# Batched 64-token attention on eight cores: scores on four row groups in four banks, with keys, queries and weighted sums sharing two banks

## The chip, the cores and the metric

The kernel runs on the 8 cores of one Trainium2 chip. Each core has its own 64 of the 512 sequences and runs the same program; the cores exchange nothing. The metric is the device time of the slowest core in microseconds, as the median of several executions.

## What is computed

For every sequence of 64 tokens and each of 8 heads of width 32: queries, keys and values by projection, scores, softmax over the keys, the weighted sum of the values, then a residual projection and a relu.

```python
def _L0_rec_ref(x, W_Q, W_K, W_V, W_res):      # x (512, 64, 128); W_Q, W_K, W_V (8, 128, 32)
    Q = jnp.einsum('bnd,hdk->bhnk', x, W_Q)
    K = jnp.einsum('bnd,hdk->bhnk', x, W_K)
    V = jnp.einsum('bnd,hdk->bhnk', x, W_V)
    scores = jnp.einsum('bhnk,bhmk->bhnm', Q, K) * SCALE
    attn = jax.nn.softmax(scores, axis=-1)
    ctx = jnp.einsum('bhnm,bhmk->bhnk', attn, V)
    ctx = ctx.transpose(0, 2, 1, 3).reshape(x.shape[0], x.shape[1], H * ATT)
    return jax.nn.relu(ctx + x @ W_res)        # W_res (128, 256)
```

## The kernel before, in words

A core has 4096 tokens, held in a transposed array (128 features by 4096 tokens). A tile is 128 tokens, that is two sequences; a **pair** is two tiles, 256 tokens; there are 16 pairs, numbered q = 0 to 15 (LAST = 15). Features of the heads are cut in two chunks of 128 rows, and a chunk holds four heads of 32 rows each: these four sets of 32 partitions are the **row groups** g = 0 to 3 of the scores' matmuls.

Every engine runs a queue written out by hand, in 17 steps (s = 0 to 16); engines meet at semaphores alone. What belongs to one pair is spread over six steps:

- `round_x` and `rest_x` split the tokens into a rounded part x_hi and a rest x_lo, and a projection is three matmuls (`three_products`: w_lo x_hi, w_hi x_lo, w_hi x_hi).
- PE projects keys and queries for a **group** of two pairs at a time, 512 columns to a matmul: the keys of a group in an even step, its queries in the following odd one, both into `kq_banks` (2 PSUM banks). ACT copies them to `kT` and `qT` (`copy_group_keys`, `copy_group_queries`).
- Step s: `first_scores` multiplies queries and keys on row groups 0 and 2, `second_scores` on row groups 1 and 3. Each half writes the same two `score_banks`, so the second half waits for the end of the first (`half_scored`). A matmul here uses 32 rows and 64 columns of the array. In the trace each float32 matmul shows as two records with a weight load each, 64 records for a pair.
- DVE takes the row maxima, subtracts them (`shift`) and turns 32 by 32 blocks (`turn_blocks`); ACT takes the exponential one step later; SP and POOL then move the blocks to `probs_t` by 16 small DMAs for two pairs (`move_blocks`).
- `project_vr` (step q + 1) projects values and the residual into `vr_banks`; ACT copies them a step later (`copy_vr`).
- `attend` (step q + 5, LAG = 5) multiplies the moved blocks with the values into `ctx_banks`; its last column is the softmax's sum. DVE inverts and scales (`context`), POOL adds the residual, ACT applies the relu (`finish`), SP stores.

Eight PSUM banks are in use: two each for keys and queries, scores, values with residual, and weighted sums. A PE step in the middle is attend(s - 5), the two halves of scores(s), keys or queries of a group, project_vr(s - 1). The last two pairs are transposed by PE instead of by DMA, and the last steps stand in an order of their own. PE, ACT, DVE and POOL wait where the next instruction's semaphore is not there, and all that stands behind it in the queue waits as well.

## Time and profile before

| | |
|---|---|
| median of 2 runs | 106.81 us (106.72 and 106.9) |
| the profiled execution's own time | 106.95 us |
| its span, slowest core (core 0) | 105.1 us; cores 102.5 to 105.1 us |
| mean granted TensorE clock of the cores | 0.981 to 0.990 |
| busy, PE matmul | 93.8 us (89% of the span) |
| busy, DVE | 80.5 us (77%) |
| busy, ACT | 75.7 us (72%) |
| busy, POOL | 65.0 us (62%) |

The span runs from the first to the last instruction of the slowest core; 1.85 us of the profiled execution lie outside it. Busy shares are means over the start, the middle and the tail, which have different limits. A PE record includes the time for which the matmul is in the pipeline, so records overlap, and the distance from one start to the next tells what an operation costs PE.

### The profile page before, as it was taken

The page shows a single profiled execution, that of the slowest core. Times are in us where ns is not written, and L with a number is a line of the kernel's source. Part 1 is how long each engine was busy: PE and PEld are TensorE (multiplying, and loading weights), DVE is VectorE, ACT ScalarE, POOL GpSimd, SP SyncE. Part 2 cuts the span into 40 slices and gives each one's busy share as a digit, 9 for nine tenths or more (in the row PEclk, how much of TensorE's full clock was granted, in tenths as well). Part 3 has the DMA queues.
Part 4 walks back from the last instruction along what each step waited for, and adds up shares of the span by engine and source line. Part 5 has one row for each costly group of instructions (what it writes and reads, how often), then busy time and mean ns, then how long its engine had stood idle before and what let it go on. Part 6 is the DMA issues. An engine that isn't in the chain of part 4 may idle for free.

```text
span 105.1 us, 4994 instructions; the slowest of 8 cores (102.5 to 105.1 us)
## 1 busy us (share of the span) xinstructions
PE 93.8 (89%) x2218; PEld 73.2 (70%) x2219; DVE 80.5 (77%) x103; ACT 75.7 (72%) x134; POOL 65.0 (62%) x106
## 2 busy tenths in 40 slices
PE   5998999899999999999999999999999999978500
PEld 2376766778777878787878777777787877876400
DVE  1542999998898998989898989888989753691960
ACT  4113574979898688888888888889797986967220
POOL 7002997679249939972898189906980596524810
PEclk9999999999999999999999999999999999999985
DMA  1789410037306611954096408631775067324453
GB/s 46 203 222 301 192 41 0 6 76 232 98 0 188 188 36 26 287 172 131 8 277 197 128 12 246 207 110 48 214 236 156 6 187 238 109 88 128 161 195 113
DMA packets 10021, 14.48 MB, mean 138 GB/s; under 512 B 2192, under 2 KB 6800, under 8 KB 9872
## 3 DMA queue, kind: packets, MB, share of 16 engines
q1 hardware_dynamic: 7920, 10.23, 30.4%
q0 software_dynamic: 1792, 3.67, 12.9%
q8 instruction: 17, 0.28, 1.2%
q10 hardware_dynamic: 288, 0.26, 0.7%
q14 instruction: 4, 0.03, 0.1%
HBM read 2.62 MB, written 4.19 MB: 65 GB/s over the span
## 4 chain that ended last, share of the span: by engine, by line
PE 79%; DVE 14%; issue 2%; ACT 1%
PE kq_banks L304 22%; PE score_banks L360 19%; PE vr_banks L304 19%; PE ctx_banks L426 13%; PE ctx_banks L434 4%; DVE row_max L603 3%; DVE x_hi L671 2%; DVE shifted L612 2%; PE kq_banks L426 1%; DVE turned L627 1%; DVE shifted L618 1%; PE score_banks L403 1%; PE score_banks L426 1%; DVE context_sb L651 1%; DVE out_sb L661 1%
## 5 line engine op out<-in xcount | busy, mean ns | idle before, releaser
L188 POOL DMA_DIRECT2D probs_t<-probs x56 | 27.8, 504 | 2.4 <-ACT probs L524 2.4
L269 POOL TENSOR_TENSOR out_sb<-res_sb,context_sb 128x512 f32<-128x512 f32 x15 | 19.3, 1286 | 15.0 <-DVE context_sb L638 15.0
L511 ACT ACTIVATE v_blocks<-vr_banks 64x256 f32<-64x256 f32 x60 | 23.0, 384 | 5.2 <-PE vr_banks L304 4.7
L603 DVE TENSOR_REDUCE row_max<-score_banks 128x16 f32<-128x1024 f32 x16 | 19.6, 1223 | 7.9 <-PE score_banks L360 7.5
L360 PE MATMUL score_banks<-kT,qT 32*64 32x64 f32 x1024 | 22.2, 223 | 2.0 <-DVE shifted L612 0.5
L360 PEld LDWEIGHTS score_banks<-kT,qT 32*64 32x64 f32 x1024 | 17.8, 132 | 7.4 <-PE score_banks L360 3.4
L252 POOL TENSOR_TENSOR x_lo<-x_in,x_hi 128x256 fp32r<-128x256 f32 x15 | 10.9, 734 | 16.4 <-DVE x_hi L671 9.3
L627 DVE STREAM_TRANSPOSE turned<-shifted 128x1024 f32<-128x1024 f32 x14 | 17.4, 1246 | 0.5
L612 DVE TENSOR_TENSOR shifted<-score_banks,row_max 128x1024 f32<-128x1024 f32 x14 | 17.1, 1224 | 0.5
L426 PEld LDWEIGHTS ctx_banks<-v_blocks,probs_t 128*32 128x32 f32 (+1 forms) x864 | 13.7, 111 | 4.5 <-issue 3.9
L426 PE MATMUL ctx_banks<-v_blocks,probs_t 128*32 128x66 f32 (+1 forms) x864 | 15.9, 222 | 0.2 <-ACT v_blocks L511 0.2
L524 ACT ACTIVATE probs<-turned 128x1024 f32<-128x1024 f32 x14 | 14.7, 1051 | 0.0
L304 PE MATMUL kq_banks<-x_hi,w_lo 128*128 128x512 f32 (+1 forms) x32 | 14.3, 447 | 0.2 <-POOL x_lo L252 0.2
L304 PE MATMUL kq_banks<-x_lo,w_hi 128*128 128x512 f32 (+1 forms) x32 | 12.6, 394 | 0.0
L304 PE MATMUL kq_banks<-x_hi,w_hi 128*128 128x512 f32 (+1 forms) x32 | 12.3, 384 | 0.0
L304 PE MATMUL vr_banks<-w_lo,x_hi 128*128 128x512 f32 x30 | 12.0, 398 | 0.0
L304 PE MATMUL vr_banks<-w_hi,x_lo 128*128 128x512 f32 x30 | 11.7, 390 | 0.0
L304 PE MATMUL vr_banks<-w_hi,x_hi 128*128 128x512 f32 x30 | 11.7, 389 | 0.0
L539 ACT ACTIVATE out_sb<-out_sb 128x512 f32<-128x512 f32 x15 | 9.4, 625 | 2.9 <-POOL out_sb L269 2.9
L638 DVE TENSOR_TENSOR context_sb<-ctx_banks,inv_sum 128x512 f32<-128x512 f32 x14 | 9.7, 692 | 0.5
L493 ACT ACTIVATE qT<-kq_banks 128x1024 f32<-128x1024 f32 x7 | 7.2, 1027 | 3.6 <-PE kq_banks L304 3.6
L489 ACT ACTIVATE kT<-kq_banks 128x1024 f32<-128x1024 f32 x7 | 7.2, 1027 | 3.4 <-PE kq_banks L304 3.4
(62 smaller groups left out, 103.7 us busy)
## 6 DMA issues: line engine op xcount, KB each, us to landing
out<-out_sb SPq DMA_DIRECT2D x15, 256.0 KB, 2.5
probs_t<-probs SPq DMA_DIRECT2D x56, 64.0 KB, 2.9
probs_t<-probs POOLq DMA_DIRECT2D x56, 64.0 KB
x_in<-x_t SPq DMA_DIRECT2D x1, 1024.0 KB, 11.5
x_in<-x_t SPq DMA_DIRECT2D x1, 512.0 KB, 9.1
w_in<-w_t SPq DMA_DIRECT2D x2, 128.0 KB, 3.0
x_in<-x_t SPq DMA_DIRECT2D x1, 256.0 KB, 7.9
w_in<-w_t SPq DMA_DIRECT2D x1, 256.0 KB, 8.3
```

The source lines that it names most:

```text
L188: eng.dma_start(probs_t[g % P_RING][to:to + BLOCK, n, :, :, :].rearrange("p u hp k -> p (u hp k)"), probs[g % 2][BLOCK * n:BLOCK * n + BLO ...
L252: nc.gpsimd.tensor_tensor(x_lo[:, c], x_in[:, c], x_hi[:, c].bitcast(fp32), ALU.subtract).then_inc(x_split, 1)
L269: nc.gpsimd.tensor_tensor(out_sb[i][:, u, :], res_sb[q % R_RING][:, :, :], context_sb[q % C_RING][:, :, :], ALU.add).then_inc(added, 1)
L304: last = nc.tensor.matmul(psum, stationary, moving, start=(n == 0), stop=(n == 2))
L360: last = nc.tensor.matmul(score[j][N * b:N * b + N, u, 2 * c + i, :], qT[q // 2 % 2][rows, c, tok], kT[q // 2 % 2][rows, c, tok], start=Tr ...
L426: last = nc.tensor.matmul(ctx_of(q)[to, u].rearrange("p (j hp) e -> p j hp e", j=2)[:, :, hp, :], stationary, v_blocks[q % V_RING][:, u, n ...
L511: last = nc.scalar.activation(v_blocks[q % V_RING][64 * j:64 * j + 64, :, b, :, j, 0:ATT], v[:, :, j, :, :], ACT.Copy)
L524: nc.scalar.activation(probs[q // 2 % 2][:, :, u, :].rearrange("p c u k -> p c (u k)"), turned[q % 2][:, :, :], ACT.Exp, scale=SCALE).then ...
L603: nc.vector.tensor_reduce(out=row_max[q % 2][:, :], in_=score_banks[:, :].rearrange("p (h k) -> p h k", k=N), axis=AX.X, op=ALU.max).then_ ...
L612: last = nc.vector.tensor_tensor(shifted[q % 2][:, :].rearrange("p (kh h k) -> p h kh k", kh=2, h=2 * H), score_banks[:, :].rearrange("p ( ...
L627: nc.vector.transpose(turned[q % 2][:, :, :].rearrange("p c q -> p (c q)"), shifted[q % 2][:, :]).then_inc(turns_made, 1)
L638: nc.vector.tensor_tensor(context_sb[q % C_RING][:, :, :].rearrange("p u (h k) -> p u h k", h=H), ctx_of(q)[:, :, :, 0:ATT], inv_sum[q % 2 ...
```

## The change

Scores: all four row groups are issued one after another without the wait between halves, each row group into a bank of its own; `score_banks` has four banks instead of two, and each bank holds four blocks of 64 keys with gaps of 64 columns between them. Every reader of the scores (maxima, shift, the transposes of the tail, attend) has its index order changed accordingly.

Banks: `kq_banks` and `ctx_banks` become one pair, `kc_banks`. Keys and queries are projected for one pair at a time (12 matmuls of 256 columns in each step, one bank for keys and one for queries), and are copied by ACT in two instructions of 512 columns. Since the weighted sums of attend(s - 5) use the same two banks, project_keys(s + 1) waits for DVE to have scaled them (`scaled`), and the next attend waits for ACT's copy of the queries (`queries_copied`).

Start: POOL's `rest_x(3)` goes behind the preparation of the weights and constants, DVE rounds one pair instead of two in step 0, ACT's `round_x(1)` goes ahead of the first copy of queries and `round_x(3)` behind the second. Tail: exp(13) goes ahead of copy_vr(12), POOL's last moves go ahead of its addition, project_vr(14) and (15) come later, both transposes stand together behind attend(11), and the last two relus go from DVE to ACT. SP's stores go one step later in its queue.

```diff
-    CTX_PAIRS = {q + LAG: [q] for q in range(PAIRS - 6)}
-    CTX_PAIRS.update({LAST: [LAST - 5, LAST - 4], LAST + 1: [LAST - 3, LAST - 2, LAST - 1, LAST]})
+    CTX_PAIRS = {q + LAG: [q] for q in range(PAIRS - LAG)}
+    CTX_PAIRS[LAST + 1] = list(range(LAST - 4, PAIRS))
...
-        kq_banks = bank("kq_banks", 2)
-        score_banks = bank("score_banks", 2)
+        score_banks = bank("score_banks", 4)
         vr_banks = bank("vr_banks", 2)
-        ctx_banks = bank("ctx_banks", 2)
+        kc_banks = bank("kc_banks", 2)
+        blocks_of_64 = score_banks[:, :].rearrange("p (s o k) -> p s o k", o=2, k=N)
+        score = blocks_of_64[:, :, 0, :]
...
             def project_keys(q):
...
+                if q == 2:
+                    pe.wait_ge(first_keys_copied, 1)
+                    pe.wait_ge(queries_copied, 1)
+                elif q > LAG:
+                    pe.wait_ge(scaled, q - LAG)
+                elif q > 2:
+                    pe.wait_ge(queries_copied, q)
...
+            def scores(q):
+                pe.wait_ge(queries_copied, q + 1)
...
+                    pe.wait_ge(scores_shifted, q)
+                for c in range(CHUNKS):
+                    for u in range(2):
+                        for b in range(TB):
+                            for g in range(4):
+                                rows = slice(ATT * g, ATT * g + ATT)
...
+                                last = nc.tensor.matmul(score[N * b:N * b + N, 4 * g + 2 * u + c, :],
...
             def attend(q):
...
+                if q <= LAST - LAG:
+                    pe.wait_ge(queries_copied, q + LAG + 1)
...
             def step(s):          # PE
                 if s < LAST:
                     if s >= LAG:
                         attend(s - LAG)
-                    first_scores(s)
-                    second_scores(s)
+                    scores(s)
...
+                    project_keys(s + 1)
+                    project_queries(s + 1)
...
+                        project_vr(s - 1)
...
             def step(s):          # ACT
+                if s == LAST - 1:
+                    exp(s - 1)
                 if s >= 2:
                     copy_vr(s - 2)
...
+                if 1 <= s < LAST:
+                    copy_keys(s + 1)
+                    copy_queries(s + 1)
```

How the order moves on **PE**, in one step of the middle (an arrow points from what is read to what is written, and the shape is the output's). Before, from an attend to the first matmul of the next keys:

```order
L426 MATMUL ctx_banks<-v_blocks,probs_t 32x2x33 [waits scaled,vr_copied]
L426 MATMUL ctx_banks<-v_blocks,probs_t 32x2x33 x31
L360 MATMUL score_banks<-kT,qT 64x64 [waits scores_shifted,queries_copied]
L360 MATMUL score_banks<-kT,qT 64x64 x15
L360 MATMUL score_banks<-kT,qT 64x64 [waits half_scored]
L360 MATMUL score_banks<-kT,qT 64x64 x15
L304 MATMUL kq_banks<-x_hi,w_lo 128x512 [waits queries_copied,x_split]
```

And now, the same place:

```order
L394 MATMUL kc_banks<-v_blocks,probs_t 32x2x33 [waits queries_copied,vr_copied]
L394 MATMUL kc_banks<-v_blocks,probs_t 32x2x33 x31
L339 MATMUL score_banks<-kT,qT 64x64 [waits scores_shifted,queries_copied]
L339 MATMUL score_banks<-kT,qT 64x64 x31
L295 MATMUL kc_banks<-x_hi,w_lo 128x256 [waits scaled,x_split]
```

The wait in the middle of the scores is gone, the wait for `scaled` has gone from attend to the keys' projection behind the scores, and attend waits for `queries_copied` instead.

On **ACT**, in one step of the middle, before (the copy of a group's keys or, every other step, its queries ends the step):

```order
L511 ACTIVATE v_blocks<-vr_banks 64x2x4x32 [waits added,attended,vr_projected]
L511 ACTIVATE v_blocks<-vr_banks 64x2x4x32 x3
L515 ACTIVATE res_sb<-vr_banks 128x512
L524 ACTIVATE probs<-turned 128x4x256 [waits turns_made]
L539 ACTIVATE out_sb<-out_sb 128x512 [waits added]
L489 ACTIVATE kT<-kq_banks 128x1024 [waits scored,keys_projected]
```

And now:

```order
L467 ACTIVATE v_blocks<-vr_banks 64x2x4x32 [waits added,attended,vr_projected]
L467 ACTIVATE v_blocks<-vr_banks 64x2x4x32 x3
L471 ACTIVATE res_sb<-vr_banks 128x512
L480 ACTIVATE probs<-turned 128x4x256 [waits turns_made]
L495 ACTIVATE out_sb<-out_sb 128x512 [waits added]
L445 ACTIVATE kT<-kc_banks 128x512 [waits scored,keys_projected]
L449 ACTIVATE qT<-kc_banks 128x512 [waits queries_projected]
```

One copy of 1024 columns has become two copies of 512, for keys and for queries of the same pair, at the end of ACT's step.

On **PE** in the tail, before, from attend(11) to the last transposes:

```order
L426 MATMUL ctx_banks<-v_blocks,probs_t 32x2x33 [waits scaled,vr_copied]
L426 MATMUL ctx_banks<-v_blocks,probs_t 32x2x33 x31
L360 MATMUL score_banks<-kT,qT 64x64 [waits half_scored]
L360 MATMUL score_banks<-kT,qT 64x64 x15
L403 MATMUL kq_banks<-identity,shifted 128x128 [waits constants,vr_copied,scores_shifted]
L403 MATMUL kq_banks<-identity,shifted 128x128 x7
L426 MATMUL ctx_banks<-v_blocks,probs_t 32x2x33 [waits pool_moved0,scaled,moved0,vr_copied]
L426 MATMUL ctx_banks<-v_blocks,probs_t 32x2x33 x31
L403 MATMUL score_banks<-identity,shifted 128x128 [waits scores_shifted]
L403 MATMUL score_banks<-identity,shifted 128x128 x7
```

And now, from attend(11) to the projection of values 15:

```order
L394 MATMUL kc_banks<-v_blocks,probs_t 32x2x33 [waits scaled,vr_copied]
L394 MATMUL kc_banks<-v_blocks,probs_t 32x2x33 x31
L364 MATMUL score_banks<-identity,shifted 128x128 [waits constants,scores_shifted]
L364 MATMUL score_banks<-identity,shifted 128x128 x15
L394 MATMUL kc_banks<-v_blocks,probs_t 32x2x33 [waits pool_moved0,scaled,moved0,vr_copied]
L394 MATMUL kc_banks<-v_blocks,probs_t 32x2x33 x31
L295 MATMUL vr_banks<-w_lo,x_hi 128x512 [waits vr_copied]
```

The second half of the last scores has left this place (all of them now stand ahead of values 14 and attend(11)), the sixteen transposes stand in one block, and values 15, which were projected before attend(11), follow attend(12).

## Rows read from the trace of the kernel before

**Rows 1.** The page's first line.

```profile
span 105.1 us, 4994 instructions; the slowest of 8 cores (102.5 to 105.1 us)
```

**Rows 2.** Timeline, PE, one middle step: start, length (us), engine, line, operation.

```profile
52.74 1.14 PE L426 MATMUL ctx_banks<-v_blocks,probs_t 128*32 128x66 f32 x64
53.81 1.48 PE L360 MATMUL score_banks<-kT,qT 32*64 32x64 f32 x64
54.59 0.56 PEld L360 LDWEIGHTS score_banks<-kT,qT 32*64 32x64 f32 x32 [0.23 <-PE score_banks L360]
55.21 0.19 PEld L304 LDWEIGHTS kq_banks<-x_hi,w_lo 128*128 128x128 f32 x1
...
56.71 0.39 PE L304 MATMUL vr_banks<-w_lo,x_hi 128*128 128x512 f32 x1
...
58.16 1.14 PE L426 MATMUL ctx_banks<-v_blocks,probs_t 128*32 128x66 f32 x64
```

**Rows 3.** Timeline, DVE, the same step.

```profile
53.62 0.30 DVE L671 CAST x_hi<-x_in 128x256 fp32r<-128x256 f32 x1
53.95 0.26 DVE L632 RECIPROCAL inv_sum<-ctx_banks 128x16 f32<-128x16 f32 x1
54.24 0.69 DVE L638 TENSOR_TENSOR context_sb<-ctx_banks,inv_sum 128x512 f32<-128x512 f32 x1
55.35 1.22 DVE L603 TENSOR_REDUCE row_max<-score_banks 128x16 f32<-128x1024 f32 x1 [0.42 <-PE score_banks L360]
56.61 1.22 DVE L612 TENSOR_TENSOR shifted<-score_banks,row_max 128x1024 f32<-128x1024 f32 x1
57.87 1.25 DVE L627 STREAM_TRANSPOSE turned<-shifted 128x1024 f32<-128x1024 f32 x1
```

**Rows 4.** Timeline, ACT, the same step.

```profile
52.85 1.57 ACT L511 ACTIVATE v_blocks<-vr_banks 64x256 f32<-64x256 f32 x4 [0.33 <-PE vr_banks L304]
54.43 0.60 ACT L515 ACTIVATE res_sb<-vr_banks 128x512 f32<-128x512 f32 x1
54.93 1.05 ACT L524 ACTIVATE probs<-turned 128x1024 f32<-128x1024 f32 x1
55.87 0.62 ACT L539 ACTIVATE out_sb<-out_sb 128x512 f32<-128x512 f32 x1
56.91 1.03 ACT L493 ACTIVATE qT<-kq_banks 128x1024 f32<-128x1024 f32 x1 [0.41 <-PE kq_banks L304]
```

**Rows 5.** Timeline, PE, start: 12 matmuls of 256 columns, first, second, next operation.

```profile
9.77 0.47 PE L304 MATMUL vr_banks<-x_hi,w_lo 128*128 128x256 f32 x1
10.08 0.28 PE L304 MATMUL vr_banks<-x_lo,w_hi 128*128 128x256 f32 x1
...
11.49 0.50 PE L304 MATMUL kq_banks<-x_hi,w_lo 128*128 128x512 f32 x1
```

**Rows 6.** Timeline, start: DVE's shift(1) and the scores' weight load behind it.

```profile
16.66 1.22 DVE L612 TENSOR_TENSOR shifted<-score_banks,row_max 128x1024 f32<-128x1024 f32 x1
...
18.00 0.58 PEld L360 LDWEIGHTS score_banks<-kT,qT 32*64 32x64 f32 x32 [0.87 <-ACT qT L493]
```

**Rows 7.** Timeline, start: POOL's rests of pairs 2 and 3; ACT's copy_vr(0); attend(0).

```profile
10.01 1.43 POOL L252 TENSOR_TENSOR x_lo<-x_in,x_hi 128x256 fp32r<-128x256 f32 x2 [0.99 <-ACT x_hi L497]
...
17.59 1.56 ACT L511 ACTIVATE v_blocks<-vr_banks 64x256 f32<-64x256 f32 x4 [0.36 <-PE vr_banks L304]
...
31.08 1.14 PE L426 MATMUL ctx_banks<-v_blocks,probs_t 128*32 128x66 f32 x64
```

**Rows 8.** Timeline, tail: attend(9), transposes, attend(13) broken off, attend(14), last issue.

```profile
79.83 1.14 PE L426 MATMUL ctx_banks<-v_blocks,probs_t 128*32 128x66 f32 x64
...
90.35 0.86 PEld L403 LDWEIGHTS kq_banks<-identity,shifted 128*128 128x128 f32 x8
...
95.79 0.78 PE L426 MATMUL kq_banks<-v_blocks,probs_t 128*32 128x66 f32 x38 [0.96 <-issue]
...
96.50 1.16 PE L426 MATMUL ctx_banks<-v_blocks,probs_t 128*64 128x66 f32 x32
...
101.72 0.35 ACTq L578 DMA_DIRECT2D out<-out_sb  x1
```

More of the change, by code:

```diff
@@ L203, in step @@
                     move_blocks(sp, (s - 1) // 2, SP_BLOCKS, moved)
-                for q in CTX_PAIRS.get(s, []):
-                    if q < LAST:
-                        store(2 * q, 2, finished, q + 1)
+                for q in CTX_PAIRS.get(s - 1, []):
+                    store(2 * q, 2, finished, q + 1)
             sp.dma_start(w_in[:, 0:F], w_t[:, 0:F]).then_inc(w_loaded[0], 16)
@@ L216, in _ @@
                 step(s)
+            for q in CTX_PAIRS[LAST + 1]:
+                if q < LAST:
+                    store(2 * q, 2, finished, q + 1)
             store(TILES - 2, 1, last_finished, 1)
@@ L429, in attend, with keep_busy @@
                     last.then_inc(attended, 1)
-            def keep_busy(n):
+            def keep_busy(n, banks):
                 for _ in range(n):
-                    nc.tensor.matmul(ctx_banks[:, 0:512], zeros[:, 0:128], zeros[:, :], start=True, stop=True)
+                    nc.tensor.matmul(banks[:, 0:512], zeros[:, 0:128], zeros[:, :], start=True, stop=True)
             def step(s):
@@ L513, in copy_vr @@
                 if q < LAST:
-                    last = nc.scalar.activation(res_sb[q % R_RING][:, :, :], vr_psum(q)[:, :, F:2 * F], ACT.Copy)
+                    last = nc.scalar.activation(res_sb[q % R_RING][:, :, :], vr_psum[:, :, F:2 * F], ACT.Copy)
                 last.then_inc(vr_copied, 1)
@@ L563, in _ @@
             round_x(0)
+            round_x(1)
             copy_queries(0)
-            round_x(1)
             round_x(2)
-            round_x(3)
             copy_keys(1)
             copy_queries(1)
-            copy_group_keys(1)
+            round_x(3)
             for s in range(PAIRS):
                 step(s)
-            finish(LAST - 5)
+            exp_turned_by_pe(LAST - 1)
             exp_turned_by_pe(LAST)
-            for q in (LAST - 4, LAST - 3, LAST - 2, LAST - 1):
+            copy_vr(LAST)
+            for q in (LAST - 5, LAST - 4, LAST - 3, LAST - 2, LAST - 1):
                 finish(q)
+            for u in range(2):
+                finish_last(u)
             act.wait_ge(last_finished, 2)
@@ L613, in shift @@
                         shifted[q % 2][:, :].rearrange("p (kh h k) -> p h kh k", kh=2, h=2 * H),
-                        score_banks[:, :].rearrange("p (h kh k) -> p h kh k", kh=2, h=2 * H), most, ALU.subtract)
+                        score.rearrange("p h (kh k) -> p h kh k", kh=2), most, ALU.subtract)
                 else:
@@ L619, in shift @@
                         shifted[q % 2][:, :].rearrange("p (h j k) -> p j h k", j=2, h=H),
-                        score_banks[:, :].rearrange("p (j h k) -> p j h k", j=2, h=H), most, ALU.subtract)
+                        score.rearrange("p (j h) k -> p j h k", j=2), most, ALU.subtract)
                 last.then_inc(scores_shifted, 1)
@@ L683, in step @@
                     turn_blocks(s)
[L684 to L687 removed]
+                if s + 4 < PAIRS:
+                    round_x(s + 4)
             nc.vector.memset(zeros[:, :], 0.0).then_inc(zeros_set, 1)
@@ L695, in _ @@
                 step(s)
-            for q in (LAST - 3, LAST - 2, LAST - 1):
+            for q in range(LAST - 4, LAST):
                 context(q)
```

180 lines of the change are left out of this document (56 added, 124 removed).

## The prediction

> **What bounds the kernel now.** I read the page's first line for the span [rows 1], then the timeline of one middle step, engine by engine, because the averages mix start, middle and tail. On PE [rows 2] the step goes from attend to attend, 52.74 to 58.16: a period of 5.42 us without a hole except 0.23 us between the halves of the scores. Its parts, start to start, are attend 1.07, scores 1.40 (53.81 to 55.21), keys or queries of a group 1.50 (to 56.71), values 1.45 (to 58.16). So PE bounds the middle. The others are close behind: DVE [rows 3] waits only 0.42 us in the step, so it needs 5.42 - 0.42 = 5.00 us; ACT [rows 4] waits 0.33 and 0.41 us, so it needs 4.68 us. The reader is to see that taking time from PE's step can gain at most 0.42 us before DVE is the bound, and that this is only so if no new wait ties the engines together.
>
> The start (to attend(0) at 31.08) and the tail (from attend(9) at 79.83 to the last issue at 101.72) are costed apart [rows 7, 8]. Between lie nine periods. The sum is made against the profiled execution, 106.95 us: a span of 105.1 us and 1.85 us around it, 0.14 us above the median of 106.81.
>
> **The scores by themselves.** The second half now takes 0.62 us from its first load to the next operation, for 32 records on four tiles of the array (two row groups, two column halves) [rows 2]. With four row groups each tile has as many records in all as in one half now, so 0.62 us is the lower end for all 64 records; less is excluded, since a tile still takes its records one after another. The upper end is 2 x 0.62 = 1.24 us, if eight tiles overlap no better than four and only the wait goes. The trace has no eight tiles at once. I take 0.65, nearest to the half, because only the number of tiles changes. PE's own work falls by 0.75 us per step.
>
> The Trainium skill speaks against this gain: "TensorE: Matmul & The Clock Gate", section "Wait — 56ns, not 53.3ns?", has starts of matmuls never closer than about 25 ns. By it 64 records would take an estimated 64 x 25 ns = 1.6 us; the trace disagrees, with 32 records in 0.62 us [rows 2], 19 ns each.
>
> **The middle.** The point is where the saved time goes. keys(s + 1) now write the banks that attend(s - 5) has filled, and must wait until DVE has scaled them. From the start of attend: the reciprocal starts 1.21 us later (52.74 to 53.95) [rows 2, 3], the scaling 0.29 later and takes 0.69 (54.24 to 54.93). DVE's end reaches a PE instruction with two waits 0.12 us later (shift ends at 17.88, load at 18.00) [rows 6]. So the keys start 1.21 + 0.29 + 0.69 + 0.12 = 2.31 us after attend, while PE is through attend and scores at 1.07 + 0.65 = 1.72. PE gets a hole of 0.59 us: most of the saving turns into a wait. The cover for the scores is 2.31 - 1.07 = 1.24 us, so at either end of their cost the period does not change.
>
> Behind the wait: 12 matmuls of 256 columns. At the start they came every 0.128 us once running ((11.49 - 10.08)/11) with 0.31 us to the second; the whole took 1.72 us [rows 5]. There a zero matmul was still in the array ahead of them. For 512 columns six took 1.50 us [rows 2], the same number of columns. I take 1.53, near the row of the middle, with 1.50 and 1.72 as ends. Values stay 1.45. The period is 2.31 + 1.53 + 1.45 = 5.29 us, against 5.42.
>
> Three other loops must fit into 5.29. **ACT:** after the values' end it copies them (1.58), the residual (0.50), exponential (0.94), relu (about 0.55), then two copies of 512 columns instead of one of 1.03; the residual's copy is of that size, 0.60 alone and 0.50 to the next start [rows 4]. From attend's start the queries are copied at 0.11 + 1.58 + 0.50 + 0.94 + 0.55 + 0.50 + 0.60 = 4.78, with the handoff 4.90; the next attend needs them at 5.29, so 0.39 us is left. **DVE:** 5.00 us if the reads of four banks with gaps cost what they cost now. Unknown; the scaling reads in runs with gaps at 0.69/512 = 1.35 ns an element against 1.22/1024 = 1.19 [rows 3], so maxima and shift could cost up to 1.38 each, 5.32 in all, 0.03 beyond the period. A gain is excluded, since the same 1024 elements are read. I take the present value. **Moves:** attend waits for DMAs issued more than two steps earlier; this stays so. SP's stores, one step later in its queue, now stand behind the moves instead of ahead; POOL's queue in the middle is the same. I cost both at nothing; their cover is those two steps.
>
> Nine periods: 9 x (5.29 - 5.42) = -1.2 us. Ends: DVE's 5.00 gives -3.8, 1.72 for the keys and queries gives 5.48 and +0.5.
>
> **The start.** The copy of values 0 waits for POOL's constants and starts at 17.59. POOL now has one rest fewer ahead of them (1.43/2 = 0.72 each) [rows 7], so 16.9. From there ACT paces: values 1.58, residual 0.50, exponential 0.94, keys 0.50, queries 0.50 = 4.02 us per step [rows 4]; there is no relu yet. PE needs 0.65 + 1.53 + 1.45 and handoffs, about 3.7; DVE needs 5.00 less reciprocal and scaling (0.29 + 0.70), 4.0. Three steps lead to the copy of values 3 at 16.9 + 12.06 = 29.0; the queries of pair 5 are copied 0.1 later, and attend(0) starts at about 29.2 instead of 31.08: -1.8 us. Ends: only POOL's 0.7 is gained, or 2.2 if ACT's handoffs vanish in part. round_x(1), now ahead of the first copy of queries, is taken at nothing as long as its load has landed before those queries are projected; if not, the delay is one for the whole start. The rest of pair 3 moves behind the constants and costs PE some tenths ahead of keys(3), under ACT's pace.
>
> **The tail**, from attend(9). exp(13) now stands ahead of copy_vr(12) and waits for DVE's turn of pair 13, which ends 1.21 + 0.99 + 1.26 + 1.26 + 1.25 = 5.97 us after attend(8) [rows 2, 3], 0.7 us after attend(9); then 0.94 + 1.58 + 0.50 + 0.55 + 0.50 + 0.60 bring the last queries at 5.4, so attend(10) is at 5.55. The copy of values 13 comes behind (1.58 + 0.60), and values 14, which need its bank, start at 7.7; attend(11) follows at 9.2. The transposes then find the last shift just done; sixteen at 0.86/8 [rows 8] take 1.75, to about 12.1. attend(12) 1.07, values 15 at 1.55, attend(13) 1.07: attend(14) starts at 15.85. Before it was 96.50 - 79.83 = 16.67, with a pause of 0.96 us inside attend(13) in which PE waited for nothing that shows [rows 8]. From attend(14) to the last issue I keep 101.72 - 96.50 = 5.22; two relus moved to ACT shorten DVE's chain by less than 0.3 and stand behind ACT's other relus. Sum: -0.8 us, with ends -1.1 and +0.15 (the pause returns).
>
> **Sum:** 106.95 - 1.2 - 1.8 - 0.8 = 103.1 us.
>
> **Rivals.**
> - *The period stays where it was.* If the 256-column projection behind a PE hole has the 1.72 us of the start [rows 5], or DVE is late for the reciprocal, the period is 5.48. For it: DVE has only 0.29 us to spare and ACT 0.39, in a loop that now closes through three engines. Against: the start's excess stands in its first matmul, behind zero matmuls. Time: 106.95 + 0.5 - 1.8 - 0.8 = 104.9.
> - *The start does not move.* ACT's first copies now stand behind more rounding, which waits for loads; then only POOL's 0.7 is gained, 104.2, and with the pause in the tail 105.2.
> - *The scores do not shrink:* four row groups overlap no better than two and the phase stays at 1.24 us or more. It is hidden in the middle; at 1.40 the period is 5.45 and PE's step in the start 4.4, above its present pace of about 4.35: 106.95 + 0.3 - 0.7 - 0.8 = 105.8.
> - *Slower:* four row groups into four banks get into each other's way in loading weights, and the phase outgrows its cover of 1.24 us. Every 0.1 us beyond costs 0.1 in nine periods and about as much in the four steps of the start. At 1.40 it is the case above; from about 1.5 the kernel is slower than before; at three halves, 1.9, the period is 5.95, and 106.95 + 9 x 0.53 + 3 x 0.6 - 0.7 = 112.8. Against it: two row groups in two banks now show no such thing [rows 2].
>
> **How the numbers follow.** Two per cent of the median, about what a measurement of this kernel can tell from no change, is 2.14 us: faster means below 104.67. Forecast 0.55, its own range 102.0 to 104.2; period unchanged 0.18 (104.4 to 105.5); start unmoved 0.10 (104.2 to 105.2); scores not shrunk 0.06; slower 0.05; still better, DVE's 5.00 as the period, 0.06 (100.5 to 102). Faster: 0.55 + 0.06 and some 0.04 of the second and third, 0.65; same 0.29; slower 0.06. The range, 101.6 to 105.9, reaches to all cases but the last ones on either side.
>
> **What the profile after would show.** Right: scores of about 0.65 us; the keys' first load waiting some 0.5 us for DVE's scaling in each middle step; a period near 5.3 us with DVE idle under 0.4; attend(0) near 29.2 and attend(9) near 76.9. Wrong: a period under 5.1 (the wait is not there), or one over 5.4 with attend waiting for ACT's queries; a score phase over 1.2; attend(0) after 30.5.

## The result, and the profile after

The changed kernel takes 115.78 us (median of 11 runs, 115.02 to 117.69) against 106.90 us for the kernel before (10 runs): a ratio of 1.084, 95% interval 1.080 to 1.089. It is slower; 103.1 us was forecast. Here and below medians are over all runs, and ratios compare only runs in the faster of two states that executions on eight cores show. The profiled execution took 114.86 us, its cores 107.7 to 113.1 us at granted clocks of 0.933 to 0.979.

The page of the slowest core, core 2, in place of [rows 1]; then busy tenths and granted clock in 40 slices of 2.83 us, and an instruction queue's packets, MB and share:

```profile
span 113.1 us, 5199 instructions; the slowest of 8 cores (107.7 to 113.1 us)
...
PE   5999999998998949979399898989594995999500
...
PEclk9999999999999996799958999999999589999965
...
q8 instruction: 18, 0.29, 1.2%
```

The clock line is what to see first. Before the end it stays at full speed except at three places (6 7, 5 8, 5 8), and PE's own line has low digits just ahead of them (4, 3, 4). So the loss is not spread over all steps: most steps are right and a few are very wrong. A right one, in place of [rows 2], PE from attend to attend (start, length):

```profile
61.60 1.14 PE L394 MATMUL kc_banks<-v_blocks,probs_t 128*32 128x66 f32 x64
62.66 0.91 PE L339 MATMUL score_banks<-kT,qT 32*64 32x64 f32 x64
62.66 0.78 PEld L339 LDWEIGHTS score_banks<-kT,qT 32*64 32x64 f32 x64
...
63.93 0.36 PE L295 MATMUL kc_banks<-x_hi,w_lo 128*128 128x256 f32 x1 [0.35 <-DVE context_sb L600]
...
65.44 0.40 PE L295 MATMUL vr_banks<-w_lo,x_hi 128*128 128x512 f32 x1
...
66.92 0.27 PE L394 MATMUL kc_banks<-v_blocks,probs_t 128*32 128x66 f32 x4
```

DVE in it, in place of [rows 3]:

```profile
63.09 0.69 DVE L600 TENSOR_TENSOR context_sb<-kc_banks,inv_sum 128x512 f32<-128x512 f32 x1
63.70 1.21 DVE L565 TENSOR_REDUCE row_max<-score_banks 128x16 f32<-128x1024 f32 x1
64.95 1.23 DVE L574 TENSOR_TENSOR shifted<-score_banks,row_max 128x1024 f32<-128x1024 f32 x1
```

And ACT's last copy of the step, in place of the last of [rows 4]:

```profile
65.73 0.60 ACT L449 ACTIVATE qT<-kc_banks 128x512 f32<-128x512 f32 x1
```

From attend to attend 66.92 - 61.60 = 5.32 us. The keys wait for the scaling and start 2.33 us after attend; 1.51 later come the values, 1.48 later the next attend. This is the step that was worked out. The queries' copy ends at 66.33, 0.59 us before the attend that waits for it.

A wrong one, the step just before it, on PE and DVE:

```profile
52.99 1.14 PE L394 MATMUL kc_banks<-v_blocks,probs_t 128*32 128x66 f32 x64
54.06 0.45 PE L339 MATMUL score_banks<-kT,qT 32*64 32x64 f32 x20
56.42 0.75 PE L339 MATMUL score_banks<-kT,qT 32*64 32x64 f32 x44 [1.92 <-issue]
57.10 0.58 PE L295 MATMUL kc_banks<-x_hi,w_lo 128*128 128x256 f32 x1
...
57.21 1.22 DVE L565 TENSOR_REDUCE row_max<-score_banks 128x16 f32<-128x1024 f32 x1 [2.03 <-PE score_banks L339]
```

After 20 of 64 records of the scores PE stops for 1.92 us, and "issue" says that it waits for nothing that the profile shows. What follows is slow as well, in the view of busy times by stretch (start and end; us, busy time of PE, PEld, DVE, ACT, POOL, granted clock, DMA share, GB/s), first behind the pause, then in the right step:

```profile
57.10:61.60 4.50, 4.50 (x24) 3.91 (x19) 3.87 (x4) 1.19 (x2) 0.37 (x1) 0.63 0.38 123
...
63.93:66.92 2.99, 2.99 (x18) 2.46 (x19) 2.92 (x3) 2.40 (x4) 2.99 (x5) 1.00 0.23 63
```

The same projections take 4.50 us at a granted clock of 0.63 against 2.99 at 1.00: behind the hole part of the stretch ran at the lower of the two levels, 1.2 GHz. The waits of that core (us in total, times, longest):

```profile
PEld score_banks L339 <- issue: 8.1, 6, 2.1
```

Where the time went on core 2, stage by stage, from the starts of its attends: the start ended at 28.23 (attend(0); forecast 29.2). From attend(0) to attend(9), at 84.10, are 55.87 us against 9 x 5.29 = 47.61 forecast, +8.26; five of the nine periods are 5.30 to 5.33, the other four 8.23, 5.91, 8.61 and 6.54. Their pauses are 1.47 + 0.72 + 1.92 + 0.96 = 5.07. The other 3 us fit the slow clock: it was granted at half from 43.4 to 46.8 and from 57.0 to 60.4 us, and the second of these cost the projections 4.50 - 2.99 = 1.51 us. From attend(9) to attend(14), at 104.03, are 19.93 against 15.85, +4.08, with pauses of 1.69 and 1.23. Then 5.02 to the last issue (5.22), and 4.05 behind it, where [rows 1, 8] have 105.1 - 101.72 = 3.38. Sum: -0.97 + 8.26 + 4.08 - 0.20 + 0.67 = 11.84 us; the span is 113.1 where the forecast meant 103.1 - 1.85 = 101.25.

**The places.** Counted in PE's matmul records from the program's first, the pauses stand behind records 850, 976, 1102 and again 1735, 1862, 1988. All of them but that at 976 stand on all eight cores (0.4 to 2.3 us), that one on five, though the cores reach them up to some microseconds apart. The distance is 126 or 127 records, each with a weight load: some 254 instructions; the two groups lie 633 records apart, five times as far. An instruction queue moved 18 packets of 0.29 MB, 16 KB each; 18 x 256 is 4608, about PE's 2306 matmuls with as many loads, so it is taken as PE's. In the stalled step one packet starts just as PE runs out of work, in the DMA view of 54.2 to 54.4 us (packets, MB, share):

```profile
q8 instruction: 1, 0.02, 29.9%
```

Narrower windows put its start at 54.26; PE's 20 records end at 54.51, and it goes on at 56.42. So a theory: PE's instructions come in blocks of 16 KB, and at certain boundaries, the places between two blocks, the next block comes late. By the Trainium skill, "Runtime: NRT & Kernel Launch", section "Instruction fetch mechanics", the instruction RAM is refilled in blocks of 16 KiB, that is 256 instructions, and the next is fetched while the present one runs; the trace agrees on the size. The page calls the cost of a boundary "mostly hidden"; the trace agrees at most boundaries, as PE's 18 packets go with six pauses, and disagrees at these, with 1.92 us here.

The rival at this point: something in the new scores stops PE (eight tiles at once, or four banks), and the record numbers only mark the same step on each core. What makes some boundaries late and most not was open.

### The profile page after: what moved, and what is told of

The parts are those of the page before. It is cut to its first block, busy times and chain, and to the rows that moved or that the text cites. A ratio compares the mean times of both kernels' runs of the same rounds, so it can differ in the third digit from the quotient of the medians.

```text
span 113.1 us, 5199 instructions; the slowest of 8 cores (107.7 to 113.1 us)
## 1 busy us (share of the span) xinstructions
PE 93.9 (83%) x2306; PEld 76.8 (68%) x2306; DVE 77.1 (68%) x101; ACT 76.9 (68%) x150; POOL 65.1 (58%) x106
## 4 chain that ended last, share of the span: by engine, by line
PE 70%; issue 9%; ACT 9%; DVE 6%; POOLq 1%; POOL 1%; ACTq 0%
PE kc_banks L295 22%; PE vr_banks L295 20%; PE kc_banks L394 13%; PE score_banks L339 7%; DVE context_sb L600 4%; PE score_banks L402 4%; ACT v_blocks L467 3%; PE score_banks L364 2%; ACT probs L480 2%; DVE inv_sum L594 2%; ACT qT L449 1%; PE kc_banks L402 1%; POOLq L51 1%; ACT res_sb L471 1%; PE score_banks L394 1%
## 5 line engine op out<-in xcount | busy, mean ns | idle before, releaser
L258 POOL TENSOR_TENSOR out_sb<-res_sb,context_sb 128x512 f32<-128x512 f32 x15 | 19.2, 1285 | 16.9 <-DVE context_sb L600 16.9
L339 PE MATMUL score_banks<-kT,qT 32*64 32x64 f32 x1024 | 16.1, 232 | 7.6 <-issue 7.0
L295 PE MATMUL kc_banks<-x_hi,w_lo 128*128 128x256 f32 x60 | 20.2, 337 | 2.1 <-DVE context_sb L600 2.1
L295 PE MATMUL kc_banks<-x_hi,w_hi 128*128 128x256 f32 x60 | 18.5, 308 | 1.0 <-issue 1.0
L295 PE MATMUL kc_banks<-x_lo,w_hi 128*128 128x256 f32 x60 | 18.5, 308 | 0.0
L394 PEld LDWEIGHTS kc_banks<-v_blocks,probs_t 128*32 128x32 f32 (+1 forms) x864 | 13.7, 111 | 5.0 <-issue 4.9
L394 PE MATMUL kc_banks<-v_blocks,probs_t 128*32 128x66 f32 (+1 forms) x864 | 15.9, 222 | 0.3 <-ACT qT L449 0.3
L295 PEld LDWEIGHTS kc_banks<-x_hi,w_lo 128*128 128x128 f32 x60 | 12.8, 213 | 4.2 <-issue 2.7
L295 PEld LDWEIGHTS kc_banks<-x_hi,w_hi 128*128 128x128 f32 x60 | 13.0, 216 | 1.2 <-issue 1.2
L445 ACT ACTIVATE kT<-kc_banks 128x512 f32<-128x512 f32 x14 | 8.3, 592 | 7.1 <-PE kc_banks L295 7.1
L295 PEld LDWEIGHTS kc_banks<-x_lo,w_hi 128*128 128x128 f32 x60 | 13.0, 216 | 0.1
```

The source lines that it names most:

```text
L258: nc.gpsimd.tensor_tensor(out_sb[i][:, u, :], res_sb[q % R_RING][:, :, :], context_sb[q % C_RING][:, :, :], ALU.add).then_inc(added, 1)
L295: last = nc.tensor.matmul(psum, stationary, moving, start=(n == 0), stop=(n == 2))
L339: last = nc.tensor.matmul(score[N * b:N * b + N, 4 * g + 2 * u + c, :], qT[q % 2][rows, c, tok], kT[q % 2][rows, c, tok], start=True, stop ...
L394: last = nc.tensor.matmul(ctx_of(q)[to, u].rearrange("p (j hp) e -> p j hp e", j=2)[:, :, hp, :], stationary, v_blocks[q % V_RING][:, u, n ...
L445: nc.scalar.activation(kT[q % 2][:, :, :], key_psum(q), ACT.Copy)
```

## The experiments

**1. Do the pauses move with the count of instructions?** The zero matmuls ahead of the kernel become 72 of 57 columns instead of 8 of 512, in the changed kernel and in the one before: 64 matmuls more, the same columns.

```
-            keep_busy(8, score_banks)
+            keep_busy(72, score_banks, 57)
```

> The changed kernel, but the 8 zero matmuls of 512 columns at PE's start are 72 of 57 columns: the same columns, 64 more matmul records (128 more instructions) ahead of all other work. Instruction supply (my theory): PE's six pauses in the changed kernel stand 126 to 127 records apart, at fixed counts of instructions from the start, so they move 64 records earlier in the work. A boundary falls in the scores of steps 5 and 6, at the end of the scores of step 10, in those of 11 and 12; pauses of 0.7 to 2 us stand there, and steps 7, 8, 9, 13 and 14, where they are in the changed kernel, have none. Time 111 to 117 us. Bank loop (rival: keys, queries and weighted sums taking turns hold PE up) and transfers (rival: PE waits for moved blocks, or DMA traffic slows it): the pauses stay in steps 7, 8, 9, 13, 14 and the tail, at the same times within 1 us; 114 to 117 us.

> The kernel before with the same 64 added records at the start. Instruction supply: the pause inside attend(13) in the tail (0.96 us before) moves away from that place; the middle, where scores take 1.40 us with a wait between their halves, has no pauses as before; 105.5 to 107.5 us. Transfers: the pause stays inside attend(13) and the time at 106.9.

Measured, e1_shift: 114.57 us, ratio 1.068 [1.062, 1.074]. None of the six pauses stands where it was. PE, core 2, a step early in the middle, which now runs through, and one late in it, where pauses now stand (records 1356, 1483 and 1609):

```profile
43.62 1.14 PE L394 MATMUL kc_banks<-v_blocks,probs_t 128*32 128x66 f32 x64
44.69 0.91 PE L339 MATMUL score_banks<-kT,qT 32*64 32x64 f32 x64
...
69.25 0.75 PE L339 MATMUL score_banks<-kT,qT 32*64 32x64 f32 x45
71.15 0.44 PE L339 MATMUL score_banks<-kT,qT 32*64 32x64 f32 x19 [1.16 <-issue]
```

They depend on where the boundaries fall, but not by the rule I expected: none in steps 5 and 6, and a new one at the start (records 217 to 219, 0.7 to 3.2 us on five cores).

e1_before_shift: 108.41 us, 1.011 [1.006, 1.016]. The pause in attend(13) of [rows 8], which five of the eight cores of the kernel before show at the same record (0.4 to 1.5 us), is gone from its place on every core, so it was of this kind too. But new ones come at the start (record 218, 0.6 to 1.7 us on three cores) and late on one core, and the gain expected from its absence did not show in the time.

**2. Is it the speed of the scores?** e1_halves puts the scores' two halves and the wait between them back, in the four banks; e1_fill puts two zero matmuls between attend and scores.

```
+                for i in range(2):
...
-                            for g in range(4):
+                                for g in (i, 2 + i):
...
+                    if i == 0:
+                        pe.wait_ge(half_scored, q + 1)
```

```
+                if LAG <= q < LAST:
+                    keep_busy(2, score_banks)
```

> The changed kernel with the wait between two halves of the scores put back (row groups 0 and 2, then 1 and 3; four banks, shared banks and everything else as in the change). Instruction supply: the same number of instructions, but attend and scores take 2.47 us together in place of 1.9, so the pauses shrink by at least 0.55 us each; if they vanish, the period is 1.07 + 1.40 + 0.1 + 1.66 + 1.39 = 5.5 us and the time 104 to 107 us; if they only shrink, 107 to 112. Bank loop: the loop over the two banks is as long as in the change, 114 to 117 us. Four row groups overlapping badly: they no longer run at once, so no pauses, 104 to 106 us.

> The changed kernel with two zero matmuls of 512 columns (0.43 us) between attend and the scores in steps 5 to 14. They lie in PE's wait for DVE's scaling (0.57 us in an undisturbed step), so undisturbed periods stay at 5.3 to 5.35 us. Instruction supply: PE comes 0.43 us later to the boundary, so each pause in the scores is up to 0.43 us shorter; 111 to 115 us. Bank loop or transfers: pauses unchanged, 115 to 117 us.

Measured, e1_halves: 118.44 us, 1.106 [1.102, 1.110], slower still. PE, core 4, two stalled steps:

```profile
42.09 1.46 PE L341 MATMUL score_banks<-kT,qT 32*64 32x64 f32 x60
44.35 0.33 PE L341 MATMUL score_banks<-kT,qT 32*64 32x64 f32 x4 [0.80 <-issue]
...
51.69 0.58 PE L341 MATMUL score_banks<-kT,qT 32*64 32x64 f32 x24 [1.87 <-issue]
```

The scores run at the pace of before, on four tiles at a time, and the pauses stand at the same records. They are shorter, 5.7 us in all on the mean of the cores against 7.8, but not gone. My first theory (the faster scores alone outrun the supply) falls with this, and so does the rival of row groups in each other's way. e1_fill: 112.76 us, 1.050 [1.043, 1.057]; pauses of 0.6 to 1.7 us at 850, 976, 1735 and 1862, none at 1102 and 1988, short new ones at 1609 on three cores. Time given back to the supply may help in part, but this run doesn't show it alone: its two records more in each step also move the later boundaries by up to 20 records.

**3. Fewer instructions, more time, or other banks.** e2_half_scores issues half of the scores from step 5 on; e2_fill7 has seven zero matmuls instead of two; e2_unshared has e1_halves' order of instructions, with keys and queries back in banks apart from the weighted sums' (two banks of scores), and so without attend's wait for the queries and the keys' wait for the scaling.

```
-                for c in range(CHUNKS):
+                for c in range(CHUNKS if q < LAG else 1):
```

```
-        score_banks = bank("score_banks", 4)
+        score_banks = bank("score_banks", 2)
...
-        kc_banks = bank("kc_banks", 2)
+        kq_banks = bank("kq_banks", 2)
+        ctx_banks = bank("ctx_banks", 2)
...
-                elif q > LAG:
-                    pe.wait_ge(scaled, q - LAG)
...
-                if q <= LAST - LAG:
-                    pe.wait_ge(queries_copied, q + LAG + 1)
-                elif q in (LAST - 4, LAST - 3):
+                if 1 <= q <= LAST - 3:
                     pe.wait_ge(scaled, q)
```

> The changed kernel, from step 5 on with the scores of only one of the two feature chunks (16 matmuls instead of 32 for a pair; half of the heads' scores are left out). Waits, banks, transfers and the other engines' work stay. Instruction supply: 256 instructions of PE in a row now always hold some projections and so last over 3 us; the pauses vanish, and with them the low clock behind them; undisturbed period unchanged at 5.3 us, since keys still wait for DVE's scaling; 101.5 to 105 us. Bank loop: the loop attend, scaling, keys, queries, copies is untouched, so 114 to 116 us. Transfers: the same moves at the same times, pauses stay, 113 to 116 us.

> The changed kernel with seven zero matmuls of 512 columns (1.49 us) between attend and the scores in steps 5 to 14: more work for PE in every step. Attend, zeros and scores then last 3.4 us, about the 2.2 to 3.4 us that pass between the start of a packet of instructions and PE's going on plus its lag. Instruction supply: no pause over 0.6 us is left in the scores, the clock stays high, period 1.07 + 1.49 + 0.85 + 1.53 + 1.48 = 6.4 us, ten steps of it instead of 5.3: 102 + 11 = 113 us, 111 to 115. Bank loop or transfers: the pauses stay beside the longer period, 119 us and more.

> The kernel with halved scores of the run before (wait between halves), but with two banks for the scores, two for keys and queries, and two of their own for the weighted sums, so that attend no longer waits for the copy of the queries nor the keys for the scaling; projections by pair, start and tail stay as in the change. The number of PE's instructions and their order are those of the run with halves. If the pauses need PE to be held at attend by the shared banks, so that it cannot run ahead of the fetch: no pauses in the middle, or rare ones, period 5.45 to 5.5 us, 104 to 107 us. If the number and order of instructions alone decide: the pauses of the run with halves (1.0 to 1.5 us at the same records) stay, 112 to 117 us.

Measured, e2_half_scores: 105.84 us, 0.983 [0.975, 0.990], no pauses. PE, core 3:

```profile
47.63 1.14 PE L394 MATMUL kc_banks<-v_blocks,probs_t 128*32 128x66 f32 x64
48.69 0.49 PE L339 MATMUL score_banks<-kT,qT 32*64 32x64 f32 x32
49.96 0.35 PE L295 MATMUL kc_banks<-x_hi,w_lo 128*128 128x256 f32 x1 [0.78 <-DVE context_sb L600]
...
52.94 1.14 PE L394 MATMUL kc_banks<-v_blocks,probs_t 128*32 128x66 f32 x64
```

The period is 5.31 us, the same as in the right steps with all scores: the scores' length is covered by the keys' wait, as predicted.

e2_fill7: 120.07 us, 1.114 [1.106, 1.122]. The pauses are all but gone (0.4 to 0.8 us, on six cores; here too the added records move the boundaries), but the zeros cost more than the pauses did, PE, core 0:

```profile
50.09 1.68 PE L404 MATMUL score_banks<-zeros 128*128 128x512 bf16 x7
51.70 0.91 PE L341 MATMUL score_banks<-kT,qT 32*64 32x64 f32 x64
```

1.61 us from start to start; the period is 6.53 and the time missed the expected 111 to 115. e2_unshared: 109.43 us, 1.017 [1.011, 1.022], 9.0 us less than e1_halves with the same instructions in the same order. Pauses are left on three cores alone, one of 0.4 to 0.9 us on each. PE, core 4, in the place where e1_halves breaks off:

```profile
41.15 1.14 PE L391 MATMUL ctx_banks<-v_blocks,probs_t 128*32 128x66 f32 x64
42.22 1.48 PE L337 MATMUL score_banks<-kT,qT 32*64 32x64 f32 x64
```

The packet ahead of it, in the DMA view of 39.0 to 39.3 us (there is none from 39.3 to 42.5):

```profile
q8 instruction: 1, 0.02, 20.0%
```

It starts 2.0 us ahead of attend; on the other cores, 1.0 to 1.7 us. So the shared banks, or the waits that they need, set whether the blocks come in time.

**4. Which of the waits?** Each is added alone to e2_unshared, which needs neither. The third run changes ACT's order in the changed kernel: keys and queries are copied ahead of the relu, so that they should be there earlier.

```
# e3_wait_attend, in attend
+                if q <= LAST - LAG:
+                    pe.wait_ge(queries_copied, q + LAG + 1)
# e3_wait_keys, in project_keys
+                    if q > LAG:
+                        pe.wait_ge(scaled, q - LAG)
# e3_act: finish(q) behind copy_keys and copy_queries
```

> The kernel with separate banks of the run before (109.4 us, no pauses in the middle), with one wait added: attend(s - 5) also waits for the copy of the queries of step s, as in the change. By the trace that copy ends 0.4 to 0.7 us before attend starts, so the wait by itself costs PE no time. If this wait is what keeps PE's sequencer from running ahead of execution and so makes it ask late for its instructions: pauses of 1 us and more come back in the scores at records 850, 976 and 1102 and in the tail, 114 to 118 us. If the other wait of the shared banks (keys for DVE's scaling) does it, or the sharing itself: no pauses, 109 to 110 us.

> The same kernel with separate banks, with the other wait added instead: the keys' projection also waits for DVE's scaling of attend(s - 5), as in the change. The scaling ends 2.2 to 2.3 us after attend's start and the keys start 2.47 us after it, so this wait costs no time by itself either. If it holds the sequencer: pauses at the records named for the run above, 112 to 118 us. If not: 109 to 110 us, no pauses.

> The changed kernel, but in ACT's middle steps the relu stands behind the copies of keys and queries instead of ahead of them, so that the queries are copied about 0.3 us earlier. If attend's wait for that copy holds the sequencer: requests go out earlier and pauses shrink by up to 0.3 us each or go in some steps, 110 to 114 us. If the keys' wait for the scaling holds it: pauses as in the change, 114 to 117 us. A rival for both: the later relus delay stores and cost nothing before the tail.

Measured, e3_wait_keys: 109.51 us, 1.021 [1.016, 1.026], as without it (109.43). e3_wait_attend: 120.03 us (four runs, 119.17 to 121.87), against 107.16 for the kernel before: some 10 us more than e2_unshared and e3_wait_keys, by one wait. Periods without a pause are 5.48 us in all three, so the wait costs nothing but the pauses and what follows them. ACT and PE, core 2:

```profile
39.94 0.60 ACT L448 ACTIVATE qT<-kq_banks 128x512 f32<-128x512 f32 x1
...
41.22 1.14 PE L393 MATMUL ctx_banks<-v_blocks,probs_t 128*32 128x66 f32 x64
42.28 1.46 PE L337 MATMUL score_banks<-kT,qT 32*64 32x64 f32 x60
44.55 0.33 PE L337 MATMUL score_banks<-kT,qT 32*64 32x64 f32 x4 [0.80 <-issue]
```

The packet, now only between 41.9 and 42.2 us (none from 38.5 to 41.9):

```profile
q8 instruction: 1, 0.02, 24.2%
```

The copy ends at 40.54, 0.68 us before attend starts: on the timeline attend doesn't wait for it at all. Yet the packet starts at 42.02, 0.80 us behind attend's start, where it was 2.04 us ahead of it in e2_unshared (39.11 and 41.15). All eight cores agree: 0.6 to 0.8 us behind with this wait, 1.0 to 2.0 us ahead without it, 1.1 to 1.8 us ahead with the keys' wait instead. PE goes on 2.5 us after the packet's start (44.55), as in the changed kernel 2.16 us after it (56.42 and 54.26). That is the cause as far as it is shown: the wait does not hold back PE's work, it holds back the request for the next block, by 1.6 to 2.9 us. e3_act: 115.99 us, 1.075 [1.068, 1.082], the same pauses. It tests little: the copy ends 0.68 us ahead of attend where it was 0.59 to 0.68, as the queries are no earlier from PE.

**5. The wait later, and the boundaries elsewhere.** e4_split lets attend's first tile wait for the copy of the keys and only its second tile, 64 instructions later, for that of the queries. e4_split_tail adds the order of relus of e3_half_tail (experiment 6). On that, e5_start and e5_hop add small zero matmuls (8 columns) ahead of values, which shift the boundaries: 16 in each of the steps 1 to 4, and in e5_hop 52 more in two later steps.

```
-                    pe.wait_ge(queries_copied, q + LAG + 1)
+                    pe.wait_ge(keys_copied, q + LAG)
...
                 for u in range(2):
+                    if u == 1 and q <= LAST - LAG:
+                        pe.wait_ge(queries_copied, q + LAG + 1)
```

```
+            PADS = {0: 16, 1: 16, 2: 16, 3: 16, 8: 52, 12: 52}      # e5_start: without 8 and 12
...
+                for i in range(PADS.get(q, 0)):
+                    to = BLOCK * (i % QB)
+                    nc.tensor.matmul(vr_banks[to:to + BLOCK, 0:8], zeros[:, 0:BLOCK], zeros[:, 0:8],
```

> The changed kernel with attend's wait for the copy of the queries put 64 instructions later: the first tile of attend writes the keys' bank and waits only for the copy of the keys, the second tile writes the queries' bank and waits for the copy of the queries. In the change the keys' copy ends about 1.1 us before attend, the queries' about 0.5 us. If the place of the wait in the stream is what counts: requests for instructions go out up to 1 us earlier, pauses shrink or vanish in the steps where the boundary lies just ahead of attend, 104 to 111 us. If any wait at attend for a copy of its own step holds the sequencer as long: pauses as in the change, 113 to 117 us.

> The same with the relus of pairs 10 and 11 earlier in ACT's tail, which took 1.9 us off the run with half the scores. 1 to 2 us below the run above; if the pauses vanish, 102 to 104.5 us and so faster than the kernel before.

> The run before (split wait, earlier relus; 109.0 us, six pauses) with 64 matmuls of 8 columns ahead of the values of pairs 0 to 3, 16 for each, before the first attend. They shift the boundaries of 256 instructions against the work by 64 records, as in the first experiment, but where PE has time. Instruction supply: three pauses instead of six, at records 1356, 1483 and 1609 of PE's stream (steps 10 to 12), none at 850 to 1102 and 1735 to 1988; 105.5 to 108 us. If the pauses belong to steps and not to boundaries: six pauses as before, 109 us or more.

> The same with 52 more such matmuls ahead of the values in step 9 and in step 13, about 0.9 us of extra work each, so that no boundary falls less than some 80 instructions ahead of an attend, or just behind its start, with attend and scores behind it. Instruction supply: no pause over 0.6 us in the middle, and in spite of the extra work faster than the run above and than the kernel before: 104 to 106 us. If boundaries do not matter: the pauses stay and the extra work adds 1.8 us to the run above.

Measured, e4_split: 110.38 us, 1.031 [1.025, 1.037], with pauses at the same records, 5.5 us in all on the mean of the cores against 7.8: later is better. e4_split_tail: 109.01 us, 1.017 [1.009, 1.025]. e5_start: 109.12 us, 1.010 [1.006, 1.014]; the pauses stand exactly at the records worked out beforehand, 1356, 1483 and 1609 (not at each of them on every core), and nowhere else over 0.4 us, but the time missed the expected 105.5 to 108. e5_hop: 106.65 us (12 runs), 0.990 [0.987, 0.994]: 1% below the kernel before, clear of the noise but within the 2% that counts here as no change, 8% below the changed kernel, and just above the expected range. Its page, core 3 being the slowest:

```profile
span 105.7 us, 5535 instructions; the slowest of 8 cores (102.9 to 105.7 us)
...
PEclk9999999999999999999999999999999999999995
```

PE on that core, the zeros of one step and the longest pause that is left:

```profile
54.76 0.54 PE L356 MATMUL vr_banks<-zeros 128*32 128x8 bf16 x52
...
59.20 0.80 PE L340 MATMUL score_banks<-kT,qT 32*64 32x64 f32 x51 [0.95 <-issue]
```

336 more instructions than the changed kernel, and 9.1 us less: 0.54 us of zeros step over a place where pauses came. What is left stands at record 1356 on two cores (about 1 us, where none over 0.6 was expected) and near 1990 on three (0.5 to 0.8), and the clock no longer falls in the middle.

**6. The tail.** e3_half_tail is e2_half_scores with two relus ahead of the copy of values 15 on ACT.

```
+            finish(LAST - 5)
             exp_turned_by_pe(LAST - 1)
             exp_turned_by_pe(LAST)
+            finish(LAST - 4)
             copy_vr(LAST)
-            for q in (LAST - 5, LAST - 4, LAST - 3, LAST - 2, LAST - 1):
+            for q in (LAST - 3, LAST - 2, LAST - 1):
```

> The kernel with scores of one chunk only (half of the heads' scores are left out; 105.84 us), with the relus of pairs 10 and 11 earlier in ACT's tail, so that their stores leave before those of pairs 12 to 15. In that run the last stores took 3.6 to 5.7 us from the last issue to the end, against 3.4 before the change. If the bunching of five stores in the tail costs that: 3.4 to 4.5 us on all cores and 104 to 105.2 us. If the landing of the last store itself is slower for another reason: 105.5 to 106 us.

Measured: 103.88 us, 0.969 [0.966, 0.972], 1.96 us less than e2_half_scores. The two ran on different chips, where the kernel before took 107.16 and 107.87 us; by their ratios it is some 1.5 us, and e4_split and e4_split_tail, on one chip, differ by 1.4. In the changed kernel three relus and then six stores come together at the end, core 2:

```profile
104.66 1.67 ACT L495 ACTIVATE out_sb<-out_sb 128x512 f32<-128x512 f32 x3
105.32 4.03 SPq L185 DMA_DIRECT2D out<-out_sb  x6
109.05 0.35 ACTq L540 DMA_DIRECT2D out<-out_sb  x1
```

The stores' landing (last column, median us from issue) on core 5, first e2_half_scores, then e3_half_tail:

```profile
out<-out_sb SPq DMA_DIRECT2D x1, 128.0 KB, 4.9
out<-out_sb ACTq DMA_DIRECT2D x1, 128.0 KB, 5.3
```

```profile
out<-out_sb SPq DMA_DIRECT2D x1, 128.0 KB, 2.5
out<-out_sb ACTq DMA_DIRECT2D x1, 128.0 KB, 2.8
```

Stores that are issued together land later here. Spread out, what lies behind the last issue falls to 3.6 to 3.9 us, from up to 5.7.

## Why the prediction was wrong, step by step

- **The step that failed** is "the next attend needs them at 5.29, so 0.39 us is left". The slack was there, some 0.6 us of it. But a new wait was costed by its slack alone, at zero. Experiment 4 shows that the same wait, satisfied 0.68 us ahead of use, costs some 10 us, because PE's next block of instructions is then requested too late. None of the rivals had this mechanism.
- **"With a pause of 0.96 us inside attend(13) in which PE waited for nothing that shows"** [rows 8] was read as a one-off that may or may not return. It was this limit, already in the kernel before, on five of eight cores: it moved away when 64 matmuls were added at the start. I should have asked what stops an engine that waits for nothing, and what the change does to that; attend and scores, 128 records with a load each, were to take 1.72 us.
- **The scores:** 64 loads in 0.78 us where 0.65 was taken. Mis-sized by 0.13, inside the bounds, and hidden, as the text said. The passage on the Trainium skill, "TensorE: Matmul & The Clock Gate", section "Wait — 56ns, not 53.3ns?", stands as it did: the trace disagrees with the page's 25 ns, with 64 records in 0.78 us, 12 ns each.
- **The middle's period:** 5.32 where no pause falls, forecast 5.29; the keys' start 2.33 (2.31), the projections 1.51 (1.53), values 1.48 (1.45). DVE reads four banks with gaps in 1.21 and 1.23 us, at no extra cost. Without pauses, in e2_half_scores, attend(9) comes at 76.1 to 77.0 on seven cores, forecast 76.9, and at 79.5 on the eighth, which started late.
- **The start:** attend(0) at 28.23 (28.0 to 30.0 over the cores), forecast 29.2. The copy of values 0 was mis-sized: [rows 7] puts its wait down to PE's values, where the working has POOL's constants. On core 2 the copy starts at 15.84, as soon as these values are there, 1.1 us ahead of the 16.9 worked out. From there to the copy of values 3 (27.96) are 12.12 us, forecast 12.06: ACT's pace was right.
- **The tail:** without pauses 15.95 from attend(9) to attend(14), forecast 15.85, then 5.0 (5.22). Not in the sum: ACT's relus now stand behind the last copies, the stores come together, and what lies behind the last issue is up to 2.4 us longer than the 3.38 of before. The relus' order in experiments 5 and 6 prices it at some 1.5 us.
- **The slower rival** put 112.8 us on row groups that get in each other's way. The time came out on its side, for another reason: the scores never exceed their cover.

Argued, not shown: with every block in time the middle would have gained what the sum says. The nearest to it are e3_half_tail, at 103.88 us with half of the scores' instructions from step 5 on, and with all of them e5_hop, at 106.65.

**Open** is what exactly makes PE ask for the next block. Take the pause at record 850: the block that it ends begins two or three records ahead of an attend. In the changed kernel the packet starts 0.8 to 1.0 us behind that attend's start, on all cores, and with separate banks 1.0 to 2.0 us ahead of it. This looks as if the reading ahead stopped at a wait that is not yet there and the request hung on a point some tens of instructions behind the boundary, but no run shows that point. That pauses come in threes fits it: behind a pause the next packet of the group starts only 2.6 to 5.6 us after its boundary, until the boundary, which moves by some 20 records a step, has left the place.

## What to carry to other kernels

A wait that is satisfied before it is reached can still cost, if it stands ahead of a dense burst of small matmuls: look for idle time put down to "issue" that stands at the same count of instructions on every core, and compare the instruction queue's packets with it. Such a pause in the kernel before is a limit to be costed, not an accident. Put late waits behind the burst or give them more slack (attend's wait for `scaled` in e2_unshared, met some 3 us ahead, came with short pauses on three cores alone), and if that can't be done, a few tiny matmuls can move the block boundaries off the burst.

## What the runs showed of the hardware

- After an instruction packet starts, PE goes on 2.2 to 3.5 us later, at the six pauses of the changed kernel. A block of 126 or 127 records with their loads is used up in 1.07 + 0.78 = 1.85 us in attend and scores.
- The granted clock can fall behind a pause: on core 2 behind those of 1.47, 1.92 and 1.69 us (0.63 over 57.10 to 61.60), but not behind those of 0.72, 0.96 and 1.23, and on core 0 behind one alone of six of 1.15 to 2.20 us. On core 2 the slower projections cost some 3 us in nine periods on top of 5.07 us of pauses.
- The scores' 32 x 64 tiles, eight at a time, are loaded every 12 ns; on four tiles, 64 records took 1.40 us [rows 2].
- The last stores of 128 KB landed in 2.5 and 2.8 us when earlier stores were spread out, and in 4.9 and 5.3 when bunched.
